# Attention's block transfers on ScalarE's queue, and new slots for the weights' ring and attention's transposes, in a layer of attention and a ternary feed-forward

## The chip, the cores and the metric

The program runs on the 8 cores of one Trainium2 chip. Each core has 2048 of the 16384 tokens and works alone, with a copy of all weights in its HBM. The time of a run is that of the slowest core in device microseconds. A core has five instruction queues: TensorE (PE), VectorE (DVE), ScalarE (ACT), GpSimd (POOL) and SyncE (SP). Each runs its own list in order, and they meet at semaphores only.

## The reference

```python
xn = layernorm(x)                                    # x: 2 x 8192 tokens of 2048, float32
q, k, v = (xn @ W.T for W in (Wq, Wk, Wv))           # 16 heads of 128
scores = einsum('bshd,bsgd->bshg', q, k) / sqrt(128) # the 16 heads of ONE token with each other
s = einsum('bshg,bsgd->bshd', softmax(scores), v).reshape(B, S, E) @ Wo.T
def quantize(w): return clip(round(w / (mean(abs(w)) + 1e-8)), -1, 1)
hidden = sigmoid(xn @ quantize(w1).T) * (xn @ quantize(w2).T)   # w1, w2: 5632 x 2048
g = silu(hidden @ quantize(w3).T)                    # w3: 2048 x 5632
out = x + s * g
```

## The kernel before, in words

All dense products use a Strassen-like scheme with 7 block products in place of 8. A *unit* (in `subs`, some rows of a weight against a set of 512 tokens in each of two halves) is 7 *slots*; in each slot PE runs one block product, 8 matmuls of 512 columns (22 in the last stage), on line 733. A slot's number is 7 times the unit's number plus its position 0 to 6. There are 168 units: 0 to 15 for q (0 to 9 are *singles*: one unit for each weight tile; later each tile serves two units), 16 to 47 for k and v, 48 to 131 and 132 to 135 for w1 and w2 in turn (g, u), 136 to 151 for the output weight (o, singles), 152 to 167 for w3 (d).

The order of all work is written out by hand: `Plan.fill` puts tasks into lists by slot for PE, DVE, ACT and POOL, and by a time in slots for SP. An engine runs the tasks of slot m after its own fixed work of slot m. ACT's fixed work are three snapshots of PE's banks, at positions 0, 2 and 3 (`snapshot`, lines 1088, 1093, 1098); PE may begin position 2 only when the snapshot of position 0 is done, and position 5 only when that of position 3 is. DVE's fixed work (`combine`) stands at positions 1, 4, 5, 6. Where no fixed work stands, the tasks of neighbouring slots follow each other without waiting for PE.

Around the change there are these tasks:

- **The weights' ring.** Two buffers `wf` of 1 MB. SP loads them in turn (load i waits, with all that stands behind it on SP, until the use of load i-2 is done: lines 473, 475). The uses stand on ACT: `cast` (lines 1075, 1080), two halves for each tile, and `a3`, the 48 pieces of w3 whose absolute values are summed (line 1133), three in every 14 slots from slot 336 on, while attention also runs. Four or five `sum` tasks on DVE (lines 861 to 881) follow each pair of casts.
- **ab.** 88 loads of w1 and w2 for their mean, into 5 buffers that share memory with the inputs `xs`; lines 504 to 507 on SP, line 1125 on ACT.
- **Attention.** 64 sets of 512 score columns, one every 9 slots (`SET_SLOTS`) from slot 348 on: S on PE (763, 767), maximum on DVE, exponential on ACT (1141), scaling on DVE (980, 982), T, eight transposes on PE (780, 783), a copy on DVE (989), AV on PE (793), a copy on ACT (1151). Four sets are a block. A block's q, k and v come from HBM (`ql`, `kl`, `vl`, 512 KB each in runs of 256 bytes, line 524) and its result goes back (`aost`, line 529); POOL repacks both (609, 617). `aol` (line 541) loads the results for the output weight's products. All of these transfers are issued by SP in the same list as the ring.
- **Pieces of w3.** From unit 83 on, 24 times: two casts into `lb2`, five sums, a store by POOL (`w3st`, line 623); the first cast of the next piece waits until that store has landed.

Of the kernel before, what the change touches and what calls it, by code (L numbers as in the profile page):

```python
# [47 lines left out]
SET_SLOTS = 9  # L48


class Plan:
# [50 lines left out]
    def fill(self):  # L102
# [18 lines left out]
        for z, ui, pc in prep_at:  # L121
            pi = len(self.preps)
            self.preps.append((ui, pc))
            if z < 0:
                w += [(-100, ("p", pi, 0)), (-100, ("p", pi, 1))]
                continue
            single = ui is not None and len(units[ui - 1][2]) == 1
            dstep = units[ui][0] in "qkvo" if ui is not None else False
            a = (1, 2) if single else (1, 3)
            act[z + a[0]].append(("cast", pi, 0))  # L130
            act[z + a[1]].append(("cast", pi, 1))
            if dstep:
                b = (2, 3, 4, 5) if single else (3, 5, 7, 9)
                for k in range(4):
                    dve[z + b[k]].append(("sum", pi, k))
            else:
                b = (4, 4, 6, 7, 9)
                for k in range(5):
                    dve[z + b[k]].append(("sum", pi, k - 1))
            w += [(z + a[0] - 6, ("p", pi, 0)), (z + a[1] - 6, ("p", pi, 1))]  # L140
            if pc is not None:
                pool[z + 10].append(("w3st", pi))
# [4 lines left out]
        for k in range(self.nab):  # L147
            at = s0 + (end - s0) * k // self.nab
            act[at].append(("ab", k))
            sp.append((at - 12, ("ab", k)))  # L150
# [6 lines left out]
        for k in range(48):  # L157
            at = z0 + 5 + (k // 3) * 14 + (0, 3, 6)[k % 3]
            act[at].append(("a3", k))
            w.append((at - 3, ("a", k)))  # L160
        self.gam3_at = z0 + 16 * 14 + 3

        A0 = 7 * self.gv0 + 12
        for i in range(64):
# [17 lines left out]
        for b in range(-1, 15):  # L182
            a = A0 + SET_SLOTS * (4 * b + 3)
            for q, (k0, v0) in enumerate(((25, 26), (28, 29), (31, 38), (37, 46))):
# [3 lines left out]
        self.att_end = A0 + SET_SLOTS * 63 + 15  # L188
        g = 7 * self.gv0
        sp += [(g + 1, ("kl", 0)), (g + 1.1, ("ql", 0)), (g + 1.2, ("vl", 0)), (g + 20, ("kl", 1))]  # L190
# [3 lines left out]
        at = A0 + SET_SLOTS * i3 + 9  # L194
# [88 lines left out]
def build_program():  # L283
# [179 lines left out]
    def sync_program(e):  # L463
# [13 lines left out]
        for _, task in pl.sp:  # L477
# [23 lines left out]
            elif task[0] == "ab":  # L501
# [6 lines left out]
            elif task[0] in ("ql", "kl", "vl"):  # L508
                what, bl = task
                k = what[0]  # L510
                if bl == 0:
                    for i in range(2):
                        e.wait_ge(s_cst[i], 32 * pl.stores[pl.gv0 - 1][i])
                    e.wait_ge(s_abd, pl.nab)
                elif k == "q":
                    e.wait_ge(s_S, 4 * bl)
                elif k == "v":
                    e.wait_ge(s_T, 4 * bl)
                else:
                    e.wait_ge(s_pk, 4 * bl)  # L520
                    if bl >= 2:
                        e.wait_ge(s_aost, 16 * (bl - 1))
                dst, sm = {"q": (qb, s_ql), "k": (nb, s_kl), "v": (vb, s_vl)}[k]
                e.dma_start(out=dst[:].rearrange("p (h i) r -> p h (i r)", i=8),
                            in_=d_qkv[k][:, :, bl * 128:(bl + 1) * 128].rearrange("h p t -> p h t")).then_inc(sm, 16)
            elif task[0] == "aost":
                bl = task[1]
                e.wait_ge(s_pa, 4 * bl + 4)
                e.dma_start(out=d_ao[:, :, bl * 128:(bl + 1) * 128].rearrange("h p t -> p h t"),
                            in_=nb[:].rearrange("p (h i) r -> p h (i r)", i=8)).then_inc(s_aost, 16)  # L530
            elif task[0] == "aol":
                s, r = task[1], task[2]
                e.wait_ge(s_aost, 256)
                e.wait_ge(s_av, 64)
                if s == 0:
                    e.wait_ge(s_w3st, 16 * len(piece_no))
                else:
                    e.wait_ge(s_p, 7 * pl.o0[0])
                h0, n1 = ((0, 0), (8, 0), (8, 1), (0, 1))[r]
                t0 = n1 * 1024 + s * 512  # L540
                e.dma_start(out=aop[s][r][:], in_=d_ao[h0:h0 + 8, :, t0:t0 + 512].rearrange("h p t -> p h t")
                            ).then_inc(s_aol[r], 16)
# [502 lines left out]
    def scalar_program(e):  # L1045
# [65 lines left out]
        for m in range(pl.nslot + 2):  # L1111
            if m < pl.nslot:
                snapshot(m // 7, m % 7)
            for task in pl.act[m]:
# [5 lines left out]
                elif what == "root":  # L1120
                    root(task[1])
                elif what == "ab":
# [114 lines left out]
```

## Time and profile before

| | |
|---|---|
| runs shown | 2820.51 us median of three; 2753.01, 2820.51, 3131.05 |
| the profiled execution | 2735.37 us, span 2733.8 us on its slowest core |
| spans of the cores | 2700.3 to 2733.8 us |
| busy: PE, DVE, ACT, POOL | 94%, 54%, 46%, 14% |
| chain that ended last | PE 75%, DMA 10%, DVE 7%, issue 5%, ACT 3% |
| HBM | 510.28 MB read, 101.97 MB written, 224 GB/s |

The profile is of core 7, whose span is the longest. PE is busy in 94% of the span, so what is to be won or lost are the places where PE waits or where it runs at a lower granted clock. A unit of 56 matmuls takes 12.1 us where nothing disturbs it, and about 13 us where attention's small matmuls stand between them. The sections named 2 of the page show the DMA engines at nine tenths and more from 8% to 25% of the span (the slices in which the 88 `ab` loads run beside q, k and v) and at five to eight tenths later.

### The profile page before, as it was taken

How to read it: one execution, taken by the hardware profiler on the slowest of the kernel's cores; microseconds unless marked ns; L12 is line 12 of the kernel's file. 1: busy time of each engine (PE TensorE's matmuls, PEld its weight loads, DVE VectorE, ACT ScalarE, POOL GpSimd, SP SyncE). 2: the span in 40 equal slices, each digit the busy share in tenths (PEclk: the TensorE clock that was granted, in tenths of full speed). 3: DMA queues.
4: the chain of work that ended last, by engine and by line, in shares of the span. 5: the costliest groups of instructions: out<-in, count | busy, mean ns of one | idle time of the engine just before them, and what ended most of it. 6: DMA issues, size and time to landing. Idle time of an engine off the chain costs nothing.

```text
span 2733.8 us, 39473 instructions; the slowest of 8 cores (2700.3 to 2733.8 us)
## 1 busy us (share of the span) xinstructions
PE 2565.9 (94%) x12196; PEld 1162.3 (43%) x12196; DVE 1487.8 (54%) x2296; ACT 1245.5 (46%) x1856; POOL 393.5 (14%) x472
## 2 busy tenths in 40 slices
PE   4779999999999999999999999999899999979998
PEld 1324444444444444444444444444344444434443
DVE  4843333333456656666777776777564643345333
ACT  4336566656466666645555555545344211101111
POOL 1000111111111111111111121221011111101111
PEclk8878999999999999999999999999999999989999
DMA  9479899999467767757888887787689655585552
GB/s 181 114 235 317 285 312 310 312 317 319 154 218 224 241 216 244 225 158 207 222 222 222 229 221 210 209 215 208 207 291 299 224 157 151 156 275 164 152 154 95
DMA packets 277052, 606.45 MB, mean 222 GB/s; under 512 B 145904, under 2 KB 183920, under 8 KB 236656
## 3 DMA queue, kind: packets, MB, share of 16 engines
q1 hardware_dynamic: 217648, 476.76, 57.2%
q0 software_dynamic: 59200, 127.16, 17.4%
q8 instruction: 105, 1.72, 0.3%
q14 instruction: 99, 0.81, 0.1%
HBM read 510.28 MB, written 101.97 MB: 224 GB/s over the span
## 4 chain that ended last, share of the span: by engine, by line
PE 75%; DMA 10%; DVE 7%; issue 5%; ACT 3%; SPq 0%; DVEq 0%; POOL 0%; ACTq 0%; POOLq 0%
PE bank L733 71%; DMA d_w3p<-lb 2%; DMA wf<-wo 1%; DMA xs<-x 1%; DMA rb<-d_h 1%; DMA wf<-wq 1%; DVE lb L861 1%; PE bank L767 1%; DVE eb L982 1%; DMA wf<-wv 1%; DMA wf<-w 1%; PE bank L783 1%; PE bank L763 1%; ACT eb L1141 0%; PE bank L793 0%
## 5 line engine op out<-in xcount | busy, mean ns | idle before, releaser
L733 PE MATMUL bank<-xr,lb 128*128 128x512 f16 x7616 | 1729.2, 387 | 73.9 <-ACT sn L1098 45.0
L733 PEld LDWEIGHTS bank<-xr,lb 128*128 128x128 bf16 x7616 | 744.9, 99 | 973.2 <-issue 200.8
L733 PE MATMUL bank<-rb,l 128*128 128x512 f16 x2464 | 536.3, 381 | 15.7 <-DMA rb<-d_h 15.7
L733 PEld LDWEIGHTS bank<-rb,l 128*128 128x128 fp8e4 x2464 | 241.8, 98 | 310.0 <-issue 22.1
L901 DVE TENSOR_TENSOR sn<-sn,bank 128x512 f32<-128x512 f32 x168 | 115.2, 686 | 371.8 <-PE bank L733 361.8
L1088 ACT COPY sn<-bank 128x512 f32<-128x512 f32 x168 | 98.5, 587 | 472.5 <-PE bank L733 472.0
L1093 ACT COPY sn<-bank 128x512 f32<-128x512 f32 x168 | 98.3, 585 | 268.2 <-PE bank L733 267.9
L872 DVE TENSOR_TENSOR lb<-lb 128x1024 bf16<-128x1024 bf16 x113 | 89.8, 794 | 227.1 <-ACT lb L1075 220.1
L733 PE MATMUL bank<-ao,lb 128*128 128x512 bf16 x896 | 198.1, 382 | 11.1 <-ACT sn L1098 6.1
L1075 ACT CAST lb<-wf 128x2048 bf16<-128x2048 f32 x90 | 171.2, 1902 | 57.3 <-DMA wf<-wq 22.0
L1080 ACT ACTIVATE lbi<-wf,sml 128x2048 int16<-128x2048 f32 x88 | 177.2, 2013 | 0.0
L1125 ACT ACTIVATE ab<-ab 128x2048 f32<-128x2048 f32 x88 | 168.3, 1914 | 0.0
L1098 ACT COPY sn<-bank 128x512 f32<-128x512 f32 x168 | 99.1, 590 | 147.3 <-PE bank L733 147.0
L1170 ACT ACTIVATE th<-cd 128x512 f16<-128x512 f32 x64 | 40.0, 632 | 249.5 <-DVE cd L905 165.2
L733 PEld LDWEIGHTS bank<-ao,lb 128*128 128x128 bf16 x896 | 87.4, 98 | 121.7 <-issue 23.0
L1158 ACT ACTIVATE thb<-cbh 128x512 f16<-128x512 f16 x176 | 111.7, 636 | 48.6 <-DVE cbh L905 48.5
L1141 ACT ACTIVATE eb<-bank,sml 128x128 bf16<-128x128 f32 x256 | 90.7, 371 | 65.3 <-DVE sml L976 65.3
L996 DVE SCALAR_TENSOR_TENSOR thb<-thb,cbh 128x512 f16<-128x512 f16 x176 | 118.4, 693 | 1.1 <-DVE cbh L895 1.0
L895 DVE TENSOR_TENSOR cbb<-sn,bank 128x512 bf16<-128x512 f32 x64 | 43.9, 687 | 131.1 <-PE bank L733 119.9
L1080 ACT ACTIVATE lb2i<-wf,sml 128x2048 int16<-128x2048 f32 (+1 forms) x48 | 89.7, 1870 | 51.6 <-DMA d_w3p<-lb 51.5
L602 POOL DMA_DIRECT2D d_h<-thb x44 | 33.5, 761 | 530.9 <-DVE thb L996 530.9
L1133 ACT ACTIVATE wf<-wf 128x2048 f32<-128x2048 f32 (+1 forms) x48 | 85.2, 1775 | 48.8 <-DMA wf<-w 48.7
(92 smaller groups left out, 2012.8 us busy)
## 6 DMA issues: line engine op xcount, KB each, us to landing
wf<-w SPq DMA_DIRECT2D x152, 1024.0 KB, 6.8
ab<-w SPq DMA_DIRECT2D x88, 1024.0 KB, 14.0
l<-d_w3p SPq DMA_DIRECT2D x112, 352.0 KB, 3.7
wf<-wo SPq DMA_DIRECT2D x32, 1024.0 KB, 7.8
wf<-wq SPq DMA_DIRECT2D x26, 1024.0 KB, 10.0
wf<-w SPq DMA_DIRECT2D x32, 768.0 KB, 7.1
d_h<-thb POOLq DMA_DIRECT2D x44, 512.0 KB, 5.0
wf<-wk SPq DMA_DIRECT2D x16, 1024.0 KB, 16.3
```

The costliest lines, as they stand in the source:

```text
L733: m_ = e.matmul(out=bank[PBANK[pos]][:], lhsT=lt, rhs=rt, start=(q == 0 and pos not in (2, 5)), stop=end, skip_group_check=True)
L872: e.tensor_tensor(out=L[:, 5, 0:w], in0=a11, in1=a21, op=Alu.subtract).then_inc(s_pv, 1)
L901: e.tensor_tensor(out=sn[3][:], in0=sn[1][:], in1=bank[3][:], op=Alu.add).then_inc(s_cc, 1)
L996: e.scalar_tensor_tensor(out=t, in0=t, scalar=1.0, in1=cbh[n % 2][:, c, :], op0=Alu.add, op1=Alu.mult).then_inc(s_hv, 1)
L1075: e.copy(out=L[:, 2 * half:2 * half + 2, :], in_=src[:]).then_inc(s_cast, 1)
L1080: e.activation(out=lbufi(pi)[:, 2 * half:2 * half + 2, 0:w], in_=src[:, :, 0:w], func=Act.Copy, scale=inv[:, col:col + 1]).then_inc(s_cast, 1)
L1088: e.copy(out=sn[0][:], in_=bank[0][:]).then_inc(s_snap, 1)
L1093: e.copy(out=sn[1][:], in_=bank[0][:]).then_inc(s_snap, 1)
L1098: e.copy(out=sn[2][:], in_=bank[2][:]).then_inc(s_snap, 1)
L1125: e.activation(out=ab[k % NAB][:], in_=ab[k % NAB][:], func=Act.Abs, accum_out=gacc[:, k:k + 1]).then_inc(s_abd, 1)
L1141: m_ = e.activation(out=eb[:, g, :], in_=bank[5][:, g * 128:(g + 1) * 128], func=Act.Exp, scale=ISQ, bias=nm2[:, g:g + 1], accum_out=rs[:, ...
L1158: e.activation(out=thb[:, s, HSLOT[c], :], in_=cbh[n % 2][:, c, :], func=Act.Tanh, scale=0.5).then_inc(s_th, 1)
```

## The change

Four things are moved, and no instruction that computes is added or removed.

1. `ql`, `kl`, `vl`, `aost` and `aol` leave SP's list and stand in ACT's, with the same waits, which ACT now makes. Their slots: `ql` one slot later than before, `vl` two, `kl` one, `aost` one; the first `kl`, `ql`, `vl` in slot 338, after the snapshot of position 2; the first four `aol` all in slot 932.
2. Slots of the ring's uses. Casts of singles stand at positions 0 and 3 (before 1 and 2), of all others at 1 and 4 (before 1 and 3). Sums stand one or two slots later, `w3st` one. The three `a3` of a frame of 14 slots stand at its slots 7, 10 and 12 (before 5, 8 and 11). The order of the loads in the ring is the order of the slots minus 6 (casts) or minus 3 (a3); where two are equal, the cast's load goes first.
3. The first five `ab` loads wait for the last normalisation (`s_nd` 64, the last reader of `xs`) and no longer for the last of the 32 sums over the normalised input (`s_ts` 32); they stand at slot 25 at the earliest (before 22).
4. T, the copy behind it, AV and ACT's copy of its result stand one slot later in each set. AV of one set and S of the next now fall into one slot.

```diff
-            a = (1, 2) if single else (1, 3)
+            a = (0, 3) if single else (1, 4)
...
-                b = (2, 3, 4, 5) if single else (3, 5, 7, 9)
+                b = (4, 4, 5, 6) if single else (5, 6, 7, 9)
...
-                b = (4, 4, 6, 7, 9)
+                b = (5, 5, 7, 8, 10)
...
-                pool[z + 10].append(("w3st", pi))
+                pool[z + 11].append(("w3st", pi))
...
-            sp.append((at - 12, ("ab", k)))
+            sp.append((max(at - 12, 25), ("ab", k)))
...
-            at = z0 + 5 + (k // 3) * 14 + (0, 3, 6)[k % 3]
+            at = z0 + 7 + (k // 3) * 14 + (0, 3, 5)[k % 3]
...
-            pe[a + 5].append(("T", i))
-            dve[a + 6].append(("tv", i))
-            pe[a + 8].append(("AV", i))
-            act[a + 9].append(("ao", i))
+            pe[a + 6].append(("T", i))
+            dve[a + 7].append(("tv", i))
+            pe[a + 9].append(("AV", i))
+            act[a + 10].append(("ao", i))
...
-                    sp.append((a + 1, ("ql", b + 1)))
-                    sp.append((a + 6, ("vl", b + 1)))
+                    act[a + 2].append(("ql", b + 1))
+                    act[a + 8].append(("vl", b + 1))
                 if b < 14:
-                    sp.append((a + 17, ("kl", b + 2)))
-                sp.append((a + 13, ("aost", b)))
+                    act[a + 18].append(("kl", b + 2))
+                act[a + 14].append(("aost", b))
...
-        sp += [(g + 1, ("kl", 0)), (g + 1.1, ("ql", 0)), (g + 1.2, ("vl", 0)), (g + 20, ("kl", 1))]
+        act[g + 2] += [("kl", 0), ("ql", 0), ("vl", 0)]
+        act[g + 20].append(("kl", 1))
...
-            sp.append((self.att_end, ("aol", 0, r)))
+            act[self.att_end].append(("aol", 0, r))
...
-            sp.append((o0 + 3 + 2 * i, ("aol", 1, r)))
+            act[o0 + 3 + 2 * i].append(("aol", 1, r))
...
-                    e.wait_ge(s_ts, 32)
+                    e.wait_ge(s_nd, 64)
```

(Left out: POOL's repacking moves by one slot with its set, and the bodies of the five moved transfers go from the SP program to the ACT program unchanged.)

**SP's list, where the ring turns from w1 and w2 to the first pieces of w3 (slots 336 to 361).** `w3` rows are a3's loads (1536 columns: the third of a frame), `w1` rows the two halves of a tile's cast. Before:

```order
L486 DMA wf0_100<-w3 128x2048
L486 DMA wf1_101<-w3 128x2048
L486 DMA wf0_100<-w3 128x1536
L499 DMA wf1_101<-w1 128x2048
L499 DMA wf0_100<-w1 128x2048
L486 DMA wf1_101<-w3 128x2048
L486 DMA wf0_100<-w3 128x2048
L524 DMA blkn_82<-d_k 128x16x128
L486 DMA wf1_101<-w3 128x1536
```

Now:

```order
L487 DMA wf0_100<-w3 128x2048
L487 DMA wf1_101<-w3 128x2048
L500 DMA wf0_100<-w1 128x2048
L487 DMA wf1_101<-w3 128x1536
L500 DMA wf0_100<-w1 128x2048
L487 DMA wf1_101<-w3 128x2048
L487 DMA wf0_100<-w3 128x2048
```

The load of a frame's third a3 piece has changed places with the load of the first cast half, so that the second and the third piece stand in one buffer, and so do both halves of the cast; the block transfer between them is gone.

**ACT's list at the end of the second such frame and the start of the third (slots 359 to 367).** L1088, L1093, L1098 before and L1055, L1060, L1065 now are the snapshots of positions 0, 2 and 3. Before:

```order
L1133 ACTIVATE wf0_100,gacc_94<-wf0_100 128x2048
L1093 COPY sn1_86<-bank0 128x512
L1141 ACTIVATE eb_110,sml_95<-bank5,sml_95 128x128 x4
L1098 COPY sn2_87<-bank2 128x512
L1133 ACTIVATE wf1_101,gacc_94<-wf1_101 128x1536
L1088 COPY sn0_85<-bank0 128x512
L1080 ACTIVATE lbi0_104<-wf0_100,sml_95 128x2048
```

Now:

```order
L1060 COPY sn1_86<-bank0 128x512
L1143 ACTIVATE eb_110,sml_95<-bank5,sml_95 128x128 x4
L1065 COPY sn2_87<-bank2 128x512
L1135 ACTIVATE wf0_100,gacc_94<-wf0_100 128x2048
L1135 ACTIVATE wf0_100,gacc_94<-wf0_100 128x1536
L1055 COPY sn0_85<-bank0 128x512
```

The second a3 piece has moved behind the snapshot of position 3, next to the third, and both read the buffer wf0; the snapshot of position 0 of the next unit stands right behind them.

## Rows read from the trace of the kernel before

**Rows 1.** Waits of PE: line, waited for, total us, times, longest.

```profile
PE bank L733 <- ACT sn L1098: 51.2, 18, 14.5
PE bank L783 <- DVE eb L982: 22.9, 21, 4.6
```

**Rows 2.** Line 733 by stretch: length, PE, PEld busy (count), clock, DMA share, GB/s.

```profile
146.80:258.10 111.30, 92.63 (x337) 37.23 (x336) 0.75 0.93 290
...
213.00:227.70 14.70, 14.70 (x58) 6.09 (x57) 0.81 0.96 303
312.60:324.70 12.10, 12.10 (x58) 5.49 (x56) 1.00 0.98 342
743.60:764.50 20.90, 14.34 (x57) 5.83 (x56) 0.84 0.72 233
992.00:1013.20 21.20, 15.32 (x58) 6.06 (x57) 0.84 0.67 239
1039.80:1052.80 13.00, 12.39 (x57) 5.38 (x56) 1.00 0.83 216
1267.90:1287.10 19.20, 15.11 (x57) 5.90 (x58) 0.82 0.90 257
1931.70:1950.40 18.70, 13.59 (x57) 5.70 (x56) 0.91 0.80 285
2104.00:2123.20 19.20, 14.88 (x57) 6.02 (x56) 0.82 1.01 325
```

**Rows 3.** Waits of SP's queue, same columns.

```profile
SPq L506 <- DVE xr L845: 26.2, 1, 26.2
...
SPq L522 <- DMA d_ao<-blkn: 31.8, 9, 8.1
...
SPq L513 <- DMA d_v<-cbb: 19.1, 2, 10.0
```

**Rows 4.** Timeline of DVE, SP, ACT: start, us, instruction, [idle before].

```profile
134.29 1.47 DVE L831 TENSOR_TENSOR xr<-xr,mr 128x1024 f16<-128x1024 f16 x2
...
152.09 1.28 DVE L845 TENSOR_TENSOR xr<-xr 128x1024 f16<-128x1024 f16 x2
...
153.45 0.33 SPq L507 DMA_DIRECT2D ab<-w  x1
...
165.44 1.90 ACT L1075 CAST lb<-wf 128x2048 bf16<-128x2048 f32 x1 [15.68 <-DMA wf<-wq]
```

**Rows 5.** Timeline of SP and ACT where attention begins.

```profile
736.60 0.38 SPq L524 DMA_DIRECT2D blkn<-d_k  x1
...
738.35 2.96 SPq L524 DMA_DIRECT2D blkv<-d_v  x1
...
749.99 1.91 ACT L1133 ACTIVATE wf<-wf 128x2048 f32<-128x2048 f32 x1 [6.88 <-DMA wf<-w]
```

**Rows 6.** Timeline of ACT, end of a frame (units 58, 59).

```profile
890.21 1.92 ACT L1133 ACTIVATE wf<-wf 128x2048 f32<-128x2048 f32 x1
...
892.82 0.59 ACT L1098 COPY sn<-bank 128x512 f32<-128x512 f32 x1
894.14 1.48 ACT L1133 ACTIVATE wf<-wf 128x1536 f32<-128x1536 f32 x1 [0.74 <-DMA wf<-w]
...
900.63 0.59 ACT L1088 COPY sn<-bank 128x512 f32<-128x512 f32 x1 [4.90 <-PE bank L733]
```

**Rows 7.** DMA issues, 740 to 1170 us: count, KB, us to landing.

```profile
wf<-w SPq DMA_DIRECT2D x64, 1024.0 KB, 6.8
wf<-w SPq DMA_DIRECT2D x16, 768.0 KB, 6.2
...
d_ao<-blkn SPq DMA_DIRECT2D x5, 512.0 KB, 7.9
```

**Rows 8.** Waits of ACT, whole span.

```profile
ACT lb2i L1080 <- DMA d_w3p<-lb: 51.5, 20, 4.7
```

**Rows 9.** Timeline of ACT, a piece's first cast.

```profile
1672.21 2.00 ACT L1080 ACTIVATE lb2i<-wf,sml 128x2048 int16<-128x2048 f32 x1 [4.67 <-DMA d_w3p<-lb]
```

More of the change, by code:

```diff
@@ L157, in fill @@
         for k in range(48):
-            at = z0 + 5 + (k // 3) * 14 + (0, 3, 6)[k % 3]
+            at = z0 + 7 + (k // 3) * 14 + (0, 3, 5)[k % 3]
             act[at].append(("a3", k))
             w.append((at - 3, ("a", k)))
-        self.gam3_at = z0 + 16 * 14 + 3
+        self.gam3_at = z0 + 16 * 14 + 5
         A0 = 7 * self.gv0 + 12
@@ L176, in fill @@
                 if b < 15:
-                    sp.append((a + 1, ("ql", b + 1)))
-                    sp.append((a + 6, ("vl", b + 1)))
+                    act[a + 2].append(("ql", b + 1))
+                    act[a + 8].append(("vl", b + 1))
                 if b < 14:
-                    sp.append((a + 17, ("kl", b + 2)))
-                sp.append((a + 13, ("aost", b)))
+                    act[a + 18].append(("kl", b + 2))
+                act[a + 14].append(("aost", b))
         for b in range(-1, 15):
             a = A0 + SET_SLOTS * (4 * b + 3)
-            for q, (k0, v0) in enumerate(((25, 26), (28, 29), (31, 38), (37, 46))):
+            for q, (k0, v0) in enumerate(((25, 26), (28, 30), (31, 39), (37, 47))):
                 if b + 2 < 16:
@@ L187, in fill @@
                 pool[a + v0].append(("pa", b + 1, q))
-        self.att_end = A0 + SET_SLOTS * 63 + 15
+        self.att_end = A0 + SET_SLOTS * 63 + 17
         g = 7 * self.gv0
-        sp += [(g + 1, ("kl", 0)), (g + 1.1, ("ql", 0)), (g + 1.2, ("vl", 0)), (g + 20, ("kl", 1))]
+        act[g + 2] += [("kl", 0), ("ql", 0), ("vl", 0)]
+        act[g + 20].append(("kl", 1))
         pool[g + 5] += [("pk", 0, q) for q in range(4)]
         i3 = (self.gam3_at - A0) // SET_SLOTS
-        at = A0 + SET_SLOTS * i3 + 9
+        at = A0 + SET_SLOTS * i3 + 10
         self.gam3_set = i3 + 1
@@ L505, in sync_program @@
                 else:
-                    e.wait_ge(s_ts, 32)
+                    e.wait_ge(s_nd, 64)
                 e.dma_start(out=ab[k % NAB][:], in_=d_w["g" if k < 44 else "u"][k % 44]).then_inc(s_ab[k % NAB], 16)
[L508 to L542, printed above, removed]
             elif task[0] == "rl":
@@ L1121, in scalar_program @@
                     root(task[1])
+                elif what in ("ql", "kl", "vl"):
+                    bl = task[1]
+                    k = what[0]
+                    if bl == 0:
+                        for i in range(2):
+                            e.wait_ge(s_cst[i], 32 * pl.stores[pl.gv0 - 1][i])
+                        e.wait_ge(s_abd, pl.nab)
+                    elif k == "q":
+                        e.wait_ge(s_S, 4 * bl)
+                    elif k == "v":
+                        e.wait_ge(s_T, 4 * bl)
+                    else:
+                        e.wait_ge(s_pk, 4 * bl)
+                        if bl >= 2:
+                            e.wait_ge(s_aost, 16 * (bl - 1))
+                    dst, sm = {"q": (qb, s_ql), "k": (nb, s_kl), "v": (vb, s_vl)}[k]
+                    e.dma_start(out=dst[:].rearrange("p (h i) r -> p h (i r)", i=8),
+                                in_=d_qkv[k][:, :, bl * 128:(bl + 1) * 128].rearrange("h p t -> p h t")).then_inc(sm, 16)
+                elif what == "aost":
+                    bl = task[1]
+                    e.wait_ge(s_pa, 4 * bl + 4)
+                    e.dma_start(out=d_ao[:, :, bl * 128:(bl + 1) * 128].rearrange("h p t -> p h t"),
+                                in_=nb[:].rearrange("p (h i) r -> p h (i r)", i=8)).then_inc(s_aost, 16)
+                elif what == "aol":
+                    s, r = task[1], task[2]
+                    e.wait_ge(s_aost, 256)
+                    e.wait_ge(s_av, 64)
+                    if s == 0:
+                        e.wait_ge(s_w3st, 16 * len(piece_no))
+                    else:
+                        e.wait_ge(s_p, 7 * pl.o0[0])
+                    h0, n1 = ((0, 0), (8, 0), (8, 1), (0, 1))[r]
+                    t0 = n1 * 1024 + s * 512
+                    e.dma_start(out=aop[s][r][:], in_=d_ao[h0:h0 + 8, :, t0:t0 + 512].rearrange("h p t -> p h t")
+                                ).then_inc(s_aol[r], 16)
                 elif what == "ab":
```

## The prediction, made before the changed kernel was run

> **What bounds the kernel now.** I first read the waits of PE, then cut the span into stretches of one unit, then asked in the timeline what the waiting engine had itself waited for. PE is busy in 94% of the span, so the whole question is its gaps. [Rows 2] shows what a unit costs: 12.1 us at full clock with nothing in the way, 13.0 us with attention's small matmuls, 14.7 us where the granted clock of this core is 0.81. Units that cost more stand in a few places, and [rows 1] names who ended the waits: ACT's snapshot of position 3 (51.2 us in 18 waits, the longest 14.5) and, at attention's transposes, DVE's scaled scores (22.9 us in 21 waits). A snapshot is late when ACT, which works strictly in order, stood at a cast or an a3 piece whose weights had not landed. The reader is to see in [rows 3] why they had not: SP's list holds the weight loads behind waits of other transfers.
>
> The four places that the change touches:
>
> (a) Units 4 to 9, 111.3 us [rows 2]. SP stood 26.2 us at the first `ab` load [rows 3], because the last sum over the normalised input ended at 153.4 [rows 4]. The next cast therefore began at 165.44, after 15.68 us of idleness on ACT [rows 4].
>
> (b) Unit 49, 20.9 us [rows 2]: SP waited for v's last store, then issued the first block transfers, the third of which took 2.96 us to issue; the first a3 piece came to ACT 6.88 us late [rows 5].
>
> (c) Unit 67, 21.2 us [rows 2]: SP waits for `aost` to land (31.8 us in 9 waits, longest 8.1, [rows 3]) ahead of an a3 load.
>
> (d) Units 134 and 147, 18.7 and 19.2 us [rows 2]: the cast of the output weight is late, in 134 behind the four `aol`, in 147 because a cast at position 2 stands ahead of the snapshot of position 3.
>
> **The change part by part.** The sum is made against the profiled execution's 2735.37 us. That lies below all three runs shown (2753.01 to 3131.05, median 2820.51); the distance to the lowest, 17.6 us, goes into the upper end of the range.
>
> *The first ab loads.* The last normalisation ends at 134.29 + 1.47 = 135.8 [rows 4], 17.6 us before 153.4, and the next weight load now stands ahead of the first `ab`. So PE no longer waits there. The best that units 4 to 9 can do on this core is 6 x 14.7 = 88.2 us [rows 2], 23.1 us less than now. They will not get all of it: a unit in this stretch already moves 14.7 us x 303 GB/s = 4.45 MB with the DMA engines 0.96 busy [rows 2], and five buffers of `ab` (5 MB, 16.5 us at that rate) must be filled in between. Half of these can wait in an open buffer without a stall. I take **-19**, from -9 (half of the fill falls on PE) to -23.
>
> *Block transfers off SP.* Unit 49: 20.9 - 13.0 = 7.9 us go, as the first a3 load no longer stands behind the stores. In exchange ACT issues three transfers in slot 338, and the third took 2.96 us on SP; with two of about 0.4 that is some 4 us ahead of a snapshot that PE needs two slots (3.5 us) later: +2. Net **-6** (0 to -8). Unit 67: 21.2 - 13.0 = **-8** (0 to -8). What did not show before is ACT's own wait at `kl` for the landing of `aost`: it takes 7.9 us [rows 7] and `kl` stands four slots behind, 4 x 1.86 = 7.4 us, but ACT runs the tasks of positions 3 to 6 in one go, so that the distance is three slots, or one, in some blocks. Queued behind that wait are casts, exponentials and the next snapshot; the next that PE needs comes four slots after position 3. I take **+3** (0 to +14, every one of 14 blocks 1 us).
>
> *Even slots.* At units 134 and 147 the `aol` leave SP and the second cast stands behind the snapshot of position 3: 18.7 - 12.1 = 6.6 and 19.2 - 12.1 = 7.1. Four `aol` in one slot of ACT, with their wait for the last `aost` and the last `w3st`, give some of it back, ahead of a snapshot; **-11** (-4 to -14).
>
> *T one slot later.* 22.9 us in 21 waits [rows 1]; the longest, 4.6, lies in unit 67 and is counted there. The other 18.3 are 0.9 us each, less than a slot of 1.86. **-16** (0 to -18). POOL's repacking moves along with its set and costs nothing, since POOL is idle in 86% of the span; were it late, `aost` and so `kl` on ACT would be.
>
> *The ring.* Here the change works against its name. The three a3 of a frame stand at its slots 7, 10, 12, and the casts at 15 and 18 of the same count; their loads are ordered by 4, 7, 9 and 9, 12. The tie puts the cast's load ahead of the third a3's, and SP's and ACT's new lists show the result: the second and the third a3 piece use one buffer, back to back. The third's load can be issued only when the second's use is done. [Rows 6] gives the price with the rows of a frame as it is now: the snapshot of position 3 begins at 892.82 and takes 0.59; the second piece then takes 2.0 (1.92 and its accumulator), until 895.4; the load of the third, 768 KB, lands 6.2 us after its issue at the median [rows 7], at 901.7; its use of 1.7 ends at 903.4, and the snapshot of position 0 at 904.0. Now that snapshot begins at 900.63, as soon as PE lets it, and PE needs it one slot later, at 902.5. So PE waits 1.5 us in this frame. In frames where tanh or an exponential stands between, it is more: I take 2.0, times 16 frames **+32**. Bounds: nothing, if the load lands 1.5 us sooner now that SP has no block transfers in its queue; and for the upper end unit 87 [rows 2], where a wait of 2.9 us on that snapshot also brought the clock down to 0.82 and the unit cost 19.2 - 13.0 = 6.2 us: 16 x 6.2 = +99.
>
> *Pieces of w3.* The first cast of a piece waits for the store of the piece before: 51.5 us in 20 waits, the longest 4.7 [rows 8]; an instance is [rows 9]. The last sum now stands behind one more sum and one more product on DVE, 0.64 us each (the row of two at 152.09, [rows 4]), and the store goes out so much later. 24 x 1.3 = 31 us more waiting on ACT; about half of it reaches PE, as waits near 3 us and above already delay the snapshot of position 3: **+14** (0 to +31).
>
> The sum: -19 - 6 - 8 + 3 - 11 - 16 + 32 + 14 = **-11**, which gives 2724 us.
>
> **Rivals.**
>
> *The ring costs nothing.* For: the third a3's load would be alone in the ring, and weight loads no longer stand behind 2048 runs of 256 bytes; if it lands in under 4.7 us, the wait on PE is gone. Against: the median of 16 such loads is 6.2 us. Time: 2724 - 32 = 2692, and 2678 if the pieces cost nothing either. Chance 0.22.
>
> *The ring takes the clock down too.* From a wait of 2.9 us on, as in unit 87, a frame costs 6.2 us; this needs the load to land 1.4 us later than the median, or an exponential behind the third piece. All 16 frames: -43 + 99 = +56, 2791 us, slower. For: in each frame ACT now idles through a whole load, and its order leaves nothing else to do. Against: single frames of the kernel before lost far less. Chance 0.14.
>
> *The early gains are not there.* Units 4 to 9 may be bound by DMA (0.93 busy over the whole stretch, 0.96 in unit 7, [rows 2]), so that the waits only move to the next units: -19 becomes -5, and 2738 us. Or another queue gives nothing: the same bytes share the same DMA engines, ACT's wait for v's stores takes the place of SP's in unit 49, and what delayed unit 67 delays it again: -6 and -8 become 0, 2738 us as well. Against the second speak the waits of [rows 3], which are waits in a list for a semaphore and not for bandwidth. Chance 0.14 for the two. The Trainium skill (page "DMA: Bandwidth & Descriptors", section "Issuing engines are not separate DMA queues") states the second as a rule: transfers from any engine run on the same 16 DMA engines, and issuing from several saves only the time of issuing. The trace bears that out for bandwidth; whether it holds for the time of this kernel, no run here shows yet.
>
> *Forecast*, 0.50: gains at four places and a toll in each of 16 frames that nearly cancel; its own range is 2700 to 2760.
>
> **The numbers.** About 2% is what a measurement of this kernel tells from no change: 2681 and 2790 for the profiled time. Under 2681 lies half of the first rival and a little of the forecast, 0.14; over 2790 half of the second, and runs that lie as far over their profile as those of before, 0.16; the rest, 0.70, is within. The range goes from 2678 (first rival) to 2800 (the second, and some of the 17.6 us).
>
> **What would show it.** Right: no wait of 15 us on ACT near 165 us; units 49 and 67 at 13 to 15 us; ACT's waits at a3 grow from a few at each frame's start to one of 4 to 6 us at each third piece, with a wait of PE on the snapshot of position 0 behind it, 16 times between slots 350 and 560; PE's waits at the transposes under 5 us. Wrong: a3's waits under 2 us (the ring is then innocent), clock dips in most frames (it is worse than I say), or ACT rows at `kl` with several us of idleness before the next snapshot. The forecast falls if ACT's queue takes longer than SP to issue a transfer, since each of the 72 stands ahead of a snapshot.

## The result: slower by 1.5%, where a small gain was forecast

The changed kernel took 2794.75 us (median of 4 runs, 2783.39 to 2900.41), the kernel before 2786.76 us beside it (4 runs, 2746.07 to 3131.05). The ratio is 1.0151, 95% interval 1.0086 to 1.0215: slower by 1.5%. It is worked out from the executions that were not disturbed, so it is larger than the quotient of the two medians. The forecast was 2724 us with 2678 to 2800 around it. The time lies inside that range, but the sign is wrong: -11 us was forecast, and the profiled executions stand at 2735.4 and 2795.6 us, +60.

The table shows where these went. It cuts each core's trace at the first large matmul (line 733 before, 700 after) of a unit and gives the median of the eight cores. Columns 10-47, 48-79 and 80-131 are the rest of q, k and v, the a3 frames, and the stage with the pieces of w3. (Two of the eight traces lack 18 matmul records late in the span; without these two the last two columns move by under 1 us.)

| us | to unit 0 | 0-3 | 4-9 | 10-47 | 48-79 | 80-131 | 132-135 | 136-151 | 152 to the end |
|---|---|---|---|---|---|---|---|---|---|
| before | 48.9 | 95.8 | 109.6 | 463.0 | 439.9 | 734.9 | 54.7 | 208.0 | 561.4 |
| after | 50.3 | 92.3 | 94.3 | 477.1 | 479.3 | 757.2 | 59.3 | 203.6 | 556.5 |
| difference | +1.4 | -3.5 | -15.3 | +14.1 | +39.4 | +22.3 | +4.6 | -4.4 | -4.9 |

So the early gain came, and three later stages lost several times as much.

**Who PE waits for.** The waits of PE over the whole span, after, on its slowest core, core 3 (line, what it waited for: us in total, times, longest); they answer to [rows 1]. Lines 700, 760 and 750 of after are 733, 793 and 783 of before:

```profile
PE bank L700 <- ACT sn L1065: 75.1, 31, 8.9
PE bank L700 <- ACT sn L1055: 50.6, 25, 5.5
PE bank L760 <- DVE tt L956: 15.5, 11, 3.3
...
PE bank L750 <- DVE eb L949: 0.6, 2, 0.3
```

The 22.9 us at the transposes are gone, as forecast. In their place stand ACT's snapshots of position 3 (L1065, 51.2 us before) and of position 0 (L1055), and the value product (L760), which waits for copies of DVE. The same view for ACT, in which the second row answers to [rows 8]:

```profile
ACT wf L1135 <- DMA wf<-w: 90.4, 18, 8.9
ACT lb2i L1047 <- DMA d_w3p<-lb: 73.9, 18, 8.5
...
ACT lbi L1047 <- DMA wf<-w: 38.3, 16, 5.2
```

The first row is ACT idle at an a3 piece whose load has not landed, the second ACT idle at a piece's first cast until the store of the piece before has landed (51.5 us before), the third ACT idle at the casts of g and u.

**The early ab.** The wait of 15.68 us ahead of the cast [rows 4], the first half of a tile in unit 4, is gone. In the timelines of SP and of ACT after (start, us, instruction, idle before) that cast begins at 144.76 without a wait, and the tile's second half at 154.53 after 0.27 us:

```profile
134.97 0.85 SPq L509 DMA_DIRECT2D ab<-w  x2
...
144.76 1.90 ACT L1042 CAST lb<-wf 128x2048 bf16<-128x2048 f32 x1
...
154.53 1.90 ACT L1042 CAST lb<-wf 128x2048 bf16<-128x2048 f32 x1 [0.27 <-DMA wf<-wq]
```

**A frame of the ring.** ACT after, in the frame of [rows 6], and then a row of PE (these rows, and those of [rows 6], lie in units 59 and 60):

```profile
893.79 0.59 ACT L1065 COPY sn<-bank 128x512 f32<-128x512 f32 x1 [0.82 <-PE bank L700]
894.27 1.92 ACT L1135 ACTIVATE wf<-wf 128x2048 f32<-128x2048 f32 x1
...
905.18 1.48 ACT L1135 ACTIVATE wf<-wf 128x1536 f32<-128x1536 f32 x1 [8.90 <-DMA wf<-w]
...
906.66 0.57 ACT L1055 COPY sn<-bank 128x512 f32<-128x512 f32 x1
...
904.32 0.37 PE L730 MATMUL bank<-mkr_sb,mkl_sb 32*128 32x512 bf16 x1 [2.60 <-DMA blkq<-d_q]
```

The third piece's load is issued when the second's use is over, and ACT stands 8.90 us. The snapshot of position 0 then comes at 906.66, where in [rows 6] it came as soon as PE let it. In this frame PE did not wait for it, as PE was itself late: it had stood 2.60 us for q of the next block, which ACT had issued. Unit 72, below, shows a frame in which PE did wait for the snapshot.

**Single units.** Line 700 of after by stretch (length, PE busy, PEld busy, granted clock, DMA share, GB/s), as in [rows 2]: units 4 to 9, then 48, 49, 54, 67, 72, 133, 134 and 147:

```profile
142.30:236.50 94.20, 79.05 (x337) 33.06 (x336) 0.95 1.00 316
717.70:736.40 18.70, 13.97 (x58) 5.87 (x57) 0.91 0.70 168
736.40:749.20 12.80, 12.24 (x58) 5.45 (x57) 1.00 0.60 215
806.80:824.50 17.70, 14.25 (x58) 5.72 (x57) 0.90 0.54 162
1007.90:1022.60 14.70, 12.39 (x58) 5.37 (x57) 1.00 0.82 259
1080.80:1101.80 21.00, 14.43 (x58) 5.76 (x57) 0.84 0.54 168
1987.40:2010.20 22.80, 13.87 (x58) 5.80 (x57) 0.85 0.99 266
2010.20:2022.20 12.00, 12.00 (x57) 5.45 (x56) 1.00 0.45 142
2173.30:2189.60 16.30, 12.44 (x57) 5.33 (x56) 0.99 1.01 326
```

Units 49, 67, 134 and 147 are shorter, as forecast (20.9, 21.2, 18.7 and 19.2 before, on core 7). But 48 and 133, the units just ahead of 49 and 134, were 12.1 us each and are now 18.7 and 22.8; and units 54 and 72, in frames of the ring (13.8 and 13.5 before), cost 17.7 and 21.0 at a mean clock of 0.90 and 0.84.

What such a mean hides is seen inside unit 72, in the same view:

```profile
1083.00:1085.00 2.00, 1.44 (x7) 0.47 (x5) 1.00 0.17 62
...
1087.00:1089.00 2.00, 0.00 (x0) 0.00 (x0) 0.50 0.22 76
...
1091.00:1093.00 2.00, 2.00 (x6) 0.71 (x5) 0.50 0.36 49
...
1097.00:1099.00 2.00, 2.00 (x11) 0.93 (x10) 1.00 0.91 385
```

PE stood 5.50 us for a snapshot of position 0; the granted clock fell from 2.4 to 1.2 GHz (1.00 to 0.50) while it stood, and PE then worked on at 6 matmuls in 2 us instead of 11 until it rose again. The unit lost 21.0 - 13.5 = 7.5 us (13.5 being the same unit before), 2 of them after the wait.

### The profile page after: what moved, and what is told of

Its sections match the earlier page's. It is cut to its first block, busy times and chain, and to the rows that moved or that the text cites. A ratio compares the mean times of both kernels' runs of the same rounds, so it can differ in the third digit from the quotient of the medians.

```text
span 2794.1 us, 39473 instructions; the slowest of 8 cores (2741.8 to 2794.1 us)
## 1 busy us (share of the span) xinstructions
PE 2568.3 (92%) x12196; PEld 1164.1 (42%) x12196; DVE 1481.6 (53%) x2296; ACT 1247.0 (45%) x1856; POOL 382.8 (14%) x472
## 4 chain that ended last, share of the span: by engine, by line
PE 62%; DMA 20%; ACT 6%; issue 6%; DVE 5%; ACTq 1%; DVEq 0%; POOL 0%; SPq 0%; POOLq 0%
PE bank L700 60%; DMA d_w3p<-lb 5%; DMA wf<-w 3%; DMA wf<-wq 3%; DMA d_ao<-blkn 2%; DMA ao<-d_ao 1%; DMA wf<-wo 1%; DMA wf<-wk 1%; DMA xs<-x 1%; ACT eb L1143 1%; DMA rb<-d_h 1%; DMA blkq<-d_q 1%; ACT wf L1135 1%; ACT lb L1042 1%; DVE lb L828 1%
## 5 line engine op out<-in xcount | busy, mean ns | idle before, releaser
L1055 ACT COPY sn<-bank 128x512 f32<-128x512 f32 x168 | 98.0, 583 | 389.6 <-PE bank L700 368.7
L1060 ACT COPY sn<-bank 128x512 f32<-128x512 f32 x168 | 98.1, 584 | 278.6 <-PE bank L700 265.8
L1065 ACT COPY sn<-bank 128x512 f32<-128x512 f32 x168 | 99.0, 589 | 173.9 <-PE bank L700 167.1
L1160 ACT ACTIVATE thb<-cbh 128x512 f16<-128x512 f16 x176 | 110.6, 633 | 21.0 <-DVE cbh L872 20.9
L872 DVE TENSOR_TENSOR cbh<-sn,bank 128x512 f16<-128x512 f32 x88 | 60.4, 686 | 98.4 <-PE bank L700 98.4
L839 DVE TENSOR_TENSOR lb<-lb 128x1024 bf16<-128x1024 bf16 x113 | 77.1, 682 | 54.8 <-ACT lb L1042 47.2
```

The costliest lines, as they stand in the source:

```text
L1055: e.copy(out=sn[0][:], in_=bank[0][:]).then_inc(s_snap, 1)
L1060: e.copy(out=sn[1][:], in_=bank[0][:]).then_inc(s_snap, 1)
L1065: e.copy(out=sn[2][:], in_=bank[2][:]).then_inc(s_snap, 1)
L1160: e.activation(out=thb[:, s, HSLOT[c], :], in_=cbh[n % 2][:, c, :], func=Act.Tanh, scale=0.5).then_inc(s_th, 1)
```

## Experiments: the whole change with one part taken out

Eleven kernels ran. Each ratio is to runs of the kernel before on the same chip (one for the first eight, another for the last three). Stages are cut as in the table above. Where an edit leaves a stage alone, its time agrees with that of the kernel before within some 3 us (units 80 to 131: 733.6 with the early ab alone, against 734.9).

**The ring ordered by use.** One number of the changed kernel:

```diff
-            w.append((at - 3, ("a", k)))
+            w.append((at - 3.5, ("a", k)))
```

> The changed kernel with one number altered: a3's loads are ordered by slot minus 3.5 in place of minus 3, so that the tie is gone and the ring's loads stand in the order of their uses. Theory A (the ring's order is the main loss): units 48 to 79, 439.9 us before and 479.3 in the changed kernel (medians of the cores), fall to 425 to 440, ACT's waits at a3 (90.4 us in 18) fall below 40, PE's waits on the snapshot of position 0 (50.6) below 15; all other stages stay within 4 us of the changed kernel; the whole time is some 40 us under the changed kernel, near 0.99 to 1.00 of the kernel before. Rival (ACT's queue or the new slots of the uses do it): units 48 to 79 stay above 465.

Measured: 2722.73 us, ratio 0.9966 (0.9954 to 0.9978). Units 48 to 79 went from 479.3 to 433.2 us. ACT's waits after this one edit, on core 3 from 710 to 1150 us, which are units 49 to 80 there:

```profile
ACT lbi L1046 <- DMA wf<-w: 24.4, 13, 4.3
ACT wf L1134 <- DMA wf<-w: 6.1, 6, 2.3
```

In the changed kernel they were 36.1 and 84.8 us in units 48 to 79. The tie in the ring's order is the largest loss, some 46 us, and without it the whole change is no longer slower.

**The transfers back on SP.** The changed kernel with `kl`, `ql`, `vl`, `aost`, `aol` issued from SP's list in the slots next to those of before:

```diff
-                    act[a + 2].append(("ql", b + 1))
+                    sp.append((a + 1, ("ql", b + 1)))
```

(the others alike)

> The changed kernel with the block transfers back in SP's list, one slot later than before where T's slot asks for it. Theory A (the ring's order loses in units 48 to 79; the queue loses in 80 to 135): units 48 to 79 stay at 475 or more, as the ring is as it was and SP's waits at the first block transfers and at the landing of a block's result come back; units 80 to 131 fall from 757.2 towards 740, units 132 to 135 from 59.3 to 55. Rival (the queue is the whole loss): units 48 to 79 fall to 440 too. Rival (the slots of the pieces lose in 80 to 131): that stage stays at 755.

Measured: 2762.12 us, 1.0104 (1.0080 to 1.0129). Units 48 to 79 stay at 482.9 us: the ring's loss does not depend on who issues the block transfers. Units 80 to 131 fall from 757.2 to 740.3, units 132 to 135 from 59.3 to 55.2. So the move to ACT costs some 17 and 4 us there. (The pair on one chip, the run above and the one below with both edits, gives 753.8 - 740.7 = 13 and 59.3 - 55.2 = 4.)

**The early ab alone**, on the kernel before:

```diff
-            sp.append((at - 12, ("ab", k)))
+            sp.append((max(at - 12, 25), ("ab", k)))
...
-                    e.wait_ge(s_ts, 32)
+                    e.wait_ge(s_nd, 64)
```

> The kernel before with nothing but the earlier ab loads (their wait and their place). Theory B (the stage up to unit 47 is bound by DMA, the early gain is given back): up to unit 9 some 13 us less (254.3 before, 236.9 in the changed kernel), units 10 to 47 some 10 to 14 us more (463.0 before, 477.1 in the changed kernel), together 0 to -5 us; the whole time the same as before. Rival (the new slots of casts and sums lose the 14 us): units 10 to 47 stay at 463, and the whole kernel is 13 to 17 us faster.

Measured: 2719.17 us, 0.9955 (0.9938 to 0.9972). Up to unit 9 it gains 14.8 us, and units 10 to 47 give 3.0 back (466.0). Most of the gain stays. The +14.1 of units 10 to 47 in the changed kernel is therefore not mainly a payment for it; the kernels with the new cast slots on the two chips of these runs show +3 to +10, and what the rest is stays open.

**T one slot later alone**, on the kernel before (with each set's transfers and repacking, which follow it by a slot):

```diff
-            pe[a + 5].append(("T", i))
-            dve[a + 6].append(("tv", i))
-            pe[a + 8].append(("AV", i))
-            act[a + 9].append(("ao", i))
+            pe[a + 6].append(("T", i))
+            dve[a + 7].append(("tv", i))
+            pe[a + 9].append(("AV", i))
+            act[a + 10].append(("ao", i))
```

> The kernel before with nothing but T, the copy behind it, AV and the copy of its result one slot later (and the transfers that follow them, on SP). Theory C (the term of the prediction): PE's waits at the transposes, 22.9 us, fall below 5, units 80 to 131 fall by 12 to 16 us, the whole time by 15. Rival (a wait takes its place: PE waits at AV for the copy, 15.5 us in the changed kernel against 2.5 before): units 80 to 131 stay within 4 us, with 10 us or more of waits at AV.

Measured: 2734.44 us, 0.9983 (0.9951 to 1.0014), no difference. Units 48 to 79 gain 7.4 us, most of them in unit 67 (19.4 to 13.6), units 80 to 131 only 1.1 (733.8). That stage stays, as the rival said, but not for its reason: the waits at the value product are 3.9 us on core 3, not 10. Why shows in the waits of units 80 to 131. The kernel before, core 3, PE and then ACT:

```profile
PE bank L783 <- DVE eb L982: 16.6, 18, 2.1
PE bank L733 <- ACT sn L1098: 12.7, 6, 2.9
...
PE bank L733 <- ACT sn L1088: 2.9, 4, 0.9
...
ACT lb2i L1080 <- DMA d_w3p<-lb: 43.9, 18, 5.4
```

The same core and units with T one slot later:

```profile
PE bank L733 <- ACT sn L1098: 20.6, 9, 6.6
PE bank L733 <- ACT sn L1088: 5.7, 7, 1.5
...
PE bank L783 <- DVE eb L982: 0.8, 1, 0.8
...
ACT lb2i L1080 <- DMA d_w3p<-lb: 53.0, 15, 7.6
```

15.8 us of waits at the transposes went, and 10.7 us came at the snapshots, behind a longer wait of ACT for the store. By the medians of the eight cores 16.1 went, 13.6 came, and ACT's wait for the store grew from 47.6 to 60.4 us. The reading that follows, tested below: in these units the pace is set by a loop of cast, sums, store of the piece, its landing some 11 us later, and the next piece's cast, which in the kernel before begins 0.2 us after that landing (median of the pieces, core 3). Waiting less elsewhere only means arriving earlier at that landing.

**The queue alone**, on the kernel before: all 72 block transfers from ACT, nothing else of the change.

```diff
-                    sp.append((a + 1, ("ql", b + 1)))
+                    act[a + 2].append(("ql", b + 1))
```

(the others alike)

> The kernel before with one part of the change: all 72 block transfers are issued by ACT instead of SP; slots of casts, sums, a3, T and the first ab stay. Theory A (a second queue of the same DMA engines makes the landings of the block transfers uneven, and ACT stands at them): units 49 and 67 gain some 8 us together, but units 80 to 131 lose 12 to 17 us and units 132 to 135 some 4 us, as the pair of the changed kernel and its version with the transfers on SP did; ratio 1.002 to 1.006. Theory B (the prediction's step: SP's list is freed and only a few waits at kl are added): units 49, 67, 134 and 147 gain together, minus 10 to 20 us, ratio 0.993 to 0.997. Theory C (the loss of 17 us in units 80 to 131 came only together with the later sums of the pieces): units 80 to 131 stay within 4 us of before, ratio about 0.997.

Measured: 2739.65 us, 1.0020 (0.9998 to 1.0041), no clear difference over the whole. The first theory's price of the queue came (units 80 to 131 745.9, +11.0; units 132 to 135 59.5, +4.8), the forecast's gain of 10 to 20 us did not. By unit, medians of the six cores whose trace holds every matmul: unit 49 -8.4 but unit 48 +7.1; unit 67 -5.0; unit 134 -6.4 but unit 133 +11.6; unit 87 +3.9. The two exchanges are seen in ACT's timeline of the changed kernel. First unit 48:

```profile
723.33 0.39 ACTq L1105 DMA_DIRECT2D blkn<-d_k  x1
723.92 4.17 ACTq L1105 DMA_DIRECT2D blkq<-d_q  x1
728.28 1.98 ACTq L1105 DMA_DIRECT2D blkv<-d_v  x1
730.40 0.59 ACT L1065 COPY sn<-bank 128x512 f32<-128x512 f32 x1 [6.67 <-issue]
```

The second and third issue take 6.2 us together, and the snapshot of position 3 is held so long. Then unit 133:

```profile
1982.76 0.37 ACTq L1110 DMA_DIRECT2D d_ao<-blkn  x1
...
1997.73 5.90 ACTq L1122 DMA_DIRECT2D ao<-d_ao  x4
2003.79 0.59 ACT L1060 COPY sn<-bank 128x512 f32<-128x512 f32 x1 [12.79 <-issue]
```

The first `aol` may go only when the last `aost` has landed, which here was 14.4 us after its issue ended; four issues take another 5.9; the snapshot of position 2 stands behind all of it, and PE waits 8.9 us for the one that follows it.

**Both losses out, then the pieces' slots too.** The changed kernel with the ring ordered by use and the transfers on SP, that is, with both edits above:

```diff
-            w.append((at - 3, ("a", k)))
+            w.append((at - 3.5, ("a", k)))
...
-                    act[a + 2].append(("ql", b + 1))
+                    sp.append((a + 1, ("ql", b + 1)))
```

and the same with the old slots for the 24 pieces (`pc is not None`):

```diff
-            a = (1, 4) if pc is not None else ((0, 3) if single else (1, 4))
+            a = (1, 3) if pc is not None else ((0, 3) if single else (1, 4))
...
-                b = (5, 5, 7, 8, 10) if pc is not None else (5, 5, 7, 8, 10)
+                b = (4, 4, 6, 7, 9) if pc is not None else (5, 5, 7, 8, 10)
...
-                pool[z + 11].append(("w3st", pi))
+                pool[z + 10].append(("w3st", pi))
```

> The whole change but for two things: the a3 loads are ordered in the ring as they are used, and the block transfers stay on SP. Theory A (the losses of the ring and of ACT's queue are separate and add up): the changed kernel with the transfers on SP was at 1.0104, the ring's order is worth 46 us of units 48 to 79, so 2762 - 46 = 2716 us, ratio 0.993, units 48 to 79 at about 435 us, units 80 to 131 at about 740. Rival (SP's list, with its waits for aost ahead of the a3 loads, takes back a part of what the ring gains): units 48 to 79 at 445 or more, ratio 0.997 or more.

> As the run before it, but the 24 pieces of w3 keep their old slots for casts, sums and store. If the later store of a piece makes the next piece's first cast wait (the prediction's step on the pieces), units 80 to 131 come out 6 us shorter than with the new slots, some 734 us, ratio 0.991; ACT's waits for the store go from about 66 us to about 50. If the pieces' slots are innocent, both runs agree within 3 us in units 80 to 131. Theory B (T one slot later gains nothing anywhere): both stay over 0.995.

Measured: 2703.30 us, 0.9876 (0.9808 to 0.9945), and 2700.16 us, 0.9861 (0.9807 to 0.9915). Units 48 to 79: 429.8 and 427.6. Units 80 to 131: 740.7 with the new slots, 730.5 with the old: 10 us, which is the step on the pieces (the two ratios do not tell the kernels apart). The losses are separate and add up: SP's list takes nothing back of what the ring's order gains.

**The first cast of a piece two slots later.** As the first of these two, but:

```diff
-            a = (1, 4) if pc is not None else ((0, 3) if single else (1, 4))
+            a = (3, 4) if pc is not None else ((0, 3) if single else (1, 4))
```

> As the second run, but the first cast of a piece of w3 stands in slot 3 behind the snapshot of that slot, instead of slot 1; the second in slot 4 as there. Theory A (in units 80 to 131 a chain sets the pace: sums, store of the piece, its landing after about 11 us, the next piece's cast; waits that are removed elsewhere only make ACT wait longer at the store, which is why T one slot later gained nothing there): with two slots of slack ACT's waits at the store fall from about 66 us to under 20, PE's waits on the snapshots of positions 0 and 3 in these units from some 35 us to under 12, units 80 to 131 come to 715 to 728 us and the time to a ratio of 0.985 to 0.989. Rival (the cast that starts later only delays the sums and the store by as much, so that the wait comes back in the next piece, or the two casts back to back delay the snapshot of position 0): units 80 to 131 at 735 us or more, ratio 0.992 or more.

Measured: 2699.87 us, 0.9852 (0.9793 to 0.9912), units 80 to 131 716.7 us, 24.0 less. The waits there, core 3, PE and then ACT:

```profile
PE bank L733 <- ACT sn L1088: 15.6, 7, 2.9
...
PE bank L733 <- ACT sn L1098: 2.1, 3, 1.0
...
ACT lb2i L1080 <- DMA d_w3p<-lb: 8.3, 5, 4.3
```

ACT's wait for the store is down to 8.3 us and the snapshot of position 3 is nearly free of waits; the rival, by which the cast would only push the whole loop along, is out. It is out because the sums stand in slots of their own: from the first cast's start to the store's issue it was 17.1 us (median of the pieces, core 3) and is 13.5, so the later cast did not move the store. Position 0 kept its waits (under 12 us had been expected for both together, 17.7 were measured).

**The same without T one slot later**, on the second chip:

```diff
-            pe[a + 6].append(("T", i))
+            pe[a + 5].append(("T", i))
```

(and `tv`, `AV`, `ao` one slot back likewise)

> As the version with the first cast of a piece in slot 3, but transposes, value products and their copies stand in their old slots. Theory A (T one slot later is worth its waits once the store of a piece no longer sets the pace of units 80 to 131): PE's waits at the transposes in units 80 to 131 are back at 13 to 17 us per core, those units take 728 to 734 us instead of 717, units 48 to 79 some 7 us more, the ratio is 0.991 to 0.994. Rival (the transposes' waits are hidden by something else, and it was the store alone that cost the time): units 80 to 131 within 4 us of 717, ratio 0.985 to 0.988.

Measured: 2695.20 us, 0.9866 (0.9842 to 0.9891). Units 80 to 131 take 729.8 us instead of 716.7, and 13.4 us of waits at the transposes are back on core 3 (up to 1850 us of the span). With the store out of the way T is worth 13 us there, which alone on the kernel before was 1. The stage says that clearly; the ratios of the two kernels, on two chips, overlap, and this one's is better than had been expected.

**The late cast with the transfers on ACT**, the changed kernel with these two edits:

```diff
-            w.append((at - 3, ("a", k)))
+            w.append((at - 3.5, ("a", k)))
...
-            a = (0, 3) if single else (1, 4)
+            a = (3, 4) if pc is not None else ((0, 3) if single else (1, 4))
```

> The whole change with the a3 loads ordered as they are used and the first cast of a piece in slot 3: ACT issues the block transfers. Against the same version with the transfers on SP (ratio 0.985, units 80 to 131 717 us, units 132 to 135 55.6 us). Theory A (ACT's queue costs through the store of the pieces, whose waits it lengthens, and through the wait for the last aost in unit 133): with slack at the store units 80 to 131 lose under 5 us, units 132 to 135 still lose 4 to 5 us, ratio 0.986 to 0.990. Rival (ACT standing at kl and issuing 72 transfers ahead of its snapshots costs by itself): units 80 to 131 lose 11 to 17 us again, ratio 0.991 to 0.994.

Measured: 2692.30 us, 0.9852 (0.9828 to 0.9876). Units 80 to 131 take 720.2 us, 3.5 more than with SP, where it had been 17 and 11; units 132 to 135 58.9, 3.3 more. So most of what ACT's queue cost in units 80 to 131 went away with the wait for the store, and the wait in unit 133 is a cost of its own. Over the whole kernel the ratio is the same as with SP, 0.9852, though on another chip.

**The transfers on POOL.** The same slots, in POOL's list:

```diff
-                    act[a + 2].append(("ql", b + 1))
+                    pool[a + 2].append(("ql", b + 1))
```

(the others alike)

> As the run before it, but POOL, which is idle in 86% of the span, issues the block transfers in the same slots. Theory A (what costs is who stands at the transfer's wait, not that another queue carries it): units 132 to 135 at 55 us or less, unit 48 at 13 us and units 49 and 67 both short, units 80 to 131 at 717 to 722 us, ratio 0.980 to 0.985. Rival (a queue apart from that of the weights makes landings uneven, whoever issues): some landings of over 12 us and of over 20 us for the last four, units 80 to 131 at 725 us or more, units 132 to 151 no better; ratio 0.987 or more. A third possibility: POOL takes several us to issue a transfer of 2048 runs, which delays the stores of the pieces behind it; then ACT's waits at the store are back at 40 us or more.

Measured: 2670.23 us, 0.9780 (0.9753 to 0.9807), the best of all, 22 us under the run before it on the same chip, and a little better than the first theory said. (Against the late cast with SP, on the other chip, the intervals overlap; the stage that differs is units 132 to 135, 49.1 against 55.6.) Unit 48 falls from 18.9 to 12.1 us, unit 133 from 22.5 to 12.1, and units 49, 67 and 134 are at 12.8, 14.7 and 12.1. POOL pays for it with its own idleness; its costliest wait of the new ones, in a row of its lines (busy, mean ns, idle before by releaser):

```profile
L600 POOL DMA_DIRECT2D blkn<-d_k x16 | 18.6, 1161 | 80.5 <-DMA d_ao<-blkn 73.7 <-issue 3.6 <-DMA d_v<-cbb 3.2
```

73.7 us of waiting for `aost` to land. PE's own waits for POOL's work come to 1.1 us or less on every core. ACT's wait for the pieces' store is 4.3 us over the whole span, so POOL's longer issues (1.16 us against 0.37) do not delay the stores noticeably.

## Why the prediction was wrong, step by step

The sign was lost in two places: the ring's toll, 32 us in the sum and 46 to 53 measured; and the move to ACT's queue, whose gains of 6 and 11 came to next to nothing and whose cost of 11 to 17 us in units 80 to 131 had no term.

- **The first ab loads, -19: right in place, somewhat too large.** Units 4 to 9 gained 15.3 us; alone the edit is worth 12 net of what units 10 to 47 give back.
- **Unit 49, -6: the step that named the wait and missed where it went.** Unit 49 gained 8.1 us, but the issues, priced at +2, cost unit 48 6.6 us. The three took 6.9 us on ACT, where 4 had been assumed; PE stood 4.7 us at the snapshot behind them, and the unit's mean clock was 0.91; -1.5 remained.
- **Unit 67, -8: the size nearly right, the cause not shown.** 21.2 became 14.7 on the slowest core, and 19.4 became 14.3 by the median of the cores with the queue alone. But T one slot later alone makes it 13.6, and the version with the late cast has 14.7, both with the transfers on SP. So the gain does not need the move, under which the sum had booked it: T's step brings all of it.
- **ACT's wait at `kl`, +3: the wrong wait.** ACT's waits that a trace puts down to `aost` are few (0 to 7.3 us a core in the changed kernel). What the move cost was left out of the sum: 11 to 17 us in units 80 to 131, most of which is gone once the cast no longer waits for the store (3.5).
- **Units 134 and 147, -11: nothing remained of it.** Unit 134 gained 6.7 and 147 2.9, and unit 133 lost 10.7. The sum had named the wait for the last `aost` and the four issues ahead of a snapshot, but left 2.7 us for them (6.6 + 7.1 - 11); the snapshot was held 12.79 us.
- **T, -16: the waits went, most of the time did not.** The 22 us of waits went. Alone, the step brought 7 us in units 48 to 79, most of them in unit 67, which the sum had booked elsewhere. In units 80 to 131 the prediction did not ask what is late next, and it was the store.
- **The ring, +32: the mechanism right, the size too small; this is the largest error.** ACT idled 84.8 us in 17 waits in units 48 to 79, 5.0 each, as forecast (4 to 6), and PE waited 30.9 us in 15 waits at the snapshot of position 0, 2.1 each, as forecast (2.0). The stage lost 46 to 53 us all the same (479.3 against 433.2, 482.9 against 429.8). The difference has two parts that were not in the term: 11.9 us of waits at the value product, whose copies stood on DVE behind the sums of casts that came late (2.5 us with the ring ordered by use); and the clock, whose mean was 0.84 to 0.91 in eight of these units on the slowest core, as in units 54 and 72. The forecast had given that second part to a rival and refused it a place in the sum.
- **The pieces, +14: right, +10.**

Of the rivals, "the ring takes the clock down too" was the nearest, 0.14: its 2791 us is close to the time, though by half the frames' clock and by the queue, not by all 16 frames. That the range holds the time is owed to this rival's end of it and not to the sum. That a second queue gives nothing was part of another. The Trainium skill (page "DMA: Bandwidth & Descriptors", section "Issuing engines are not separate DMA queues") says that transfers from any engine interleave on the same 16 engines and that issuing from several saves only issue time. For the sum over the kernel the rule was the better forecast: the queue alone is 1.0020. What the traces add is that the engine which issues also pays, in issue time and in standing at the transfers' waits, and that this counts where a copy for PE stands behind it. With the ring and the late cast in place it is 0.9852 from ACT and 0.9780 from POOL. Between ACT and SP the ratios differ with the early cast (0.9966 against 0.9876) and not with the late one.

## What to carry to other kernels

A tie in a hand-written order is decided by something, so look in the emitted lists who won it; here half a slot in one key was worth 46 us. Before a wait is priced as a gain, ask what loop sets the pace of its stage: here 16 us of waits brought 1 us while ACT stood at a store's round trip, and 13 once the trip had slack. Issue transfers that have to wait for other transfers from an engine with nothing due, and never ahead of a copy that the bounding engine needs.

## What the runs showed that was not expected

The block transfers' landings spread when ACT issued them, while their medians hardly rose (that of `aost` fell). Over the eight cores 6 of 512 (64 a core: all but the `aol`) landed more than 12 us after the end of their issue before, 58 in the changed kernel, 71 with the queue alone on ACT, 17 to 24 in the changed kernels with SP (24 also with T one slot later alone). The last `aol` landed 40.5 us after issue on core 3 of the changed kernel, where the slowest of before took 13.7 on any core. It is the median that misleads. The rows of the issues after (KB each, median us to landing), of which the last answers to `d_ao` in [rows 7], 7.9 us there:

```profile
blkn<-d_k ACTq DMA_DIRECT2D x16, 512.0 KB, 7.7
blkq<-d_q ACTq DMA_DIRECT2D x16, 512.0 KB, 6.6
blkv<-d_v ACTq DMA_DIRECT2D x16, 512.0 KB, 7.0
d_ao<-blkn ACTq DMA_DIRECT2D x16, 512.0 KB, 5.5
```

From POOL none of the 512 took more than 12 us (the slowest `aol` 17.3), and the profile counts the same bytes in half as many packets. After, and then with POOL:

```profile
DMA packets 277051, 606.45 MB, mean 217 GB/s; under 512 B 145904, under 2 KB 183920, under 8 KB 236656
```

```profile
DMA packets 148028, 606.45 MB, mean 227 GB/s; under 512 B 14832, under 2 KB 44656, under 8 KB 107632
```

So POOL's gain may come from freeing ACT, from these fewer packets, or from both; no run separates them. For the first speaks that 17 of its 22 us lie in units 48 and 133, where ACT's own issues and waits had held a snapshot.
